# Attention and a four-way selective scan on two images: image 0's front part by itself, image 1's padding and gate moved

**Profiler page.** The page is one execution under the profiler, slowest core; times in us unless marked ns, Lnnn a source line. Parts: engine busy times, 40 slices in busy tenths (PEclk is TensorE's granted clock), DMA queues, the critical chain, the costliest instruction groups (busy, mean ns, idle before and its releaser), DMA issues.

```text
span 148.9 us, 1813 instructions; the slowest of 8 cores (148.1 to 148.9 us)
## 1 busy us (share of the span) xinstructions
PE 128.8 (87%) x556; PEld 67.9 (46%) x556; DVE 122.3 (82%) x134; ACT 86.7 (58%) x166; POOL 96.7 (65%) x57
## 2 busy tenths in 40 slices
PE   7987989998889789987989895998879759999972
PEld 7874634364345234433422432443346314555571
DVE  1171678899999789979999999999799999998312
ACT  3168797996686647795357885455545543450121
POOL 8000000000999995799999769999996999999000
PEclk9999999999999999999999999999999999999997
DMA  2730001499992999987899979999400000100000
GB/s 57 148 132 0 0 0 70 113 121 248 264 303 37 207 234 255 268 281 137 205 265 249 327 156 169 266 248 255 132 0 0 0 2 0 22 0 0 0 0 18
DMA packets 6617, 19.32 MB, mean 130 GB/s; under 512 B 1232, under 2 KB 1616, under 8 KB 6608
## 3 DMA queue, kind: packets, MB, share of 16 engines
q1 hardware_dynamic: 5456, 17.12, 48.5%
q10 hardware_dynamic: 1152, 2.10, 4.0%
HBM read 16.99 MB, written 2.23 MB: 129 GB/s over the span
## 4 chain that ended last, share of the span: by engine, by line
PE 27%; POOL 21%; issue 20%; DVE 12%; ACT 9%; DMA 9%; SPq 0%; DVEq 0%; POOLq 0%; ACTq 0%
POOL state L1079 17%; DMA b_rep<-b_stage 6%; DVE state L1299 6%; PE ps_dec L416 5%; PE ps_y L562 4%; DVE x_in L1288 3%; DMA c_stage<-c_rows 3%; PE ps_u L543 3%; POOL x_in L1087 2%; ACT ps_dec L914 2%; PE ps_y L421 2%; POOL whole L1103 2%; PE ps_w L507 1%; PE ps_u L416 1%; ACT L969 1%
## 5 line engine op out<-in xcount | busy, mean ns | idle before, releaser
L1079 POOL TENSOR_TENSOR state<-state,c_rep 128x1024 f32<-128x1024 f32 x30 | 69.9, 2362 | 33.9 <-DVE state L1299 33.9
L1299 DVE TENSOR_TENSOR_SCAN state<-ps_dec,x_in 128x1024 f32<-128x1024 f32 x30 | 67.9, 2276 | 1.5 <-issue 1.4
L914 ACT ACTIVATE ps_dec<-step,a_neg 128x510 f32<-128x510 f32 x60 | 38.6, 678 | 22.0 <-DVE state L1299 21.5
L562 PE MATMUL ps_y<-state,packed 128*64 128x512 f32 x120 | 29.1, 605 | 6.3 <-POOL state L1079 6.3
L1288 DVE TENSOR_TENSOR x_in<-ps_u,b_rep 128x1024 f32<-128x1024 f32 x23 | 27.6, 1202 | 2.5 <-PE ps_u L543 2.5
L543 PE MATMUL ps_u<-whole,packed 128*128 128x512 f32 x40 | 21.6, 623 | 6.4 <-DVE x_in L1288 6.0
L1087 POOL TENSOR_TENSOR x_in<-du,b_rep 128x1024 f32<-128x1024 f32 x7 | 16.5, 2357 | 6.8 <-ACT du L896 6.8
L421 PEld LDWEIGHTS ps_y<-warm_zero 128*128 128x128 f32 x120 | 15.4, 191 | 6.5 <-issue 6.5
L421 PE MATMUL ps_y<-warm_zero 128*128 128x128 f32 x120 | 15.9, 276 | 0.0
L562 PEld LDWEIGHTS ps_y<-state,packed 128*64 128x64 f32 x120 | 7.3, 136 | 17.8 <-issue 8.6
L543 PEld LDWEIGHTS ps_u<-whole,packed 128*128 128x128 f32 x40 | 6.3, 188 | 18.3 <-issue 17.0
(11 more groups left out here) (176 smaller groups left out, 155.3 us busy)
## 6 DMA issues: line engine op xcount, KB each, us to landing
c_rep<-c_stage SPq DMA_DIRECT2D x16, 512.0 KB, 12.2
b_rep<-b_stage SPq DMA_DIRECT2D x14, 512.0 KB, 10.2
b_stage<-b_rows ACTq DMA_DIRECT2D x4, 256.0 KB, 8.1
c_stage<-c_rows ACTq DMA_DIRECT2D x4, 256.0 KB, 4.9
packed<-in_packed SPq DMA_DIRECT2D x1, 906.5 KB, 6.7
packed<-in_packed SPq DMA_DIRECT2D x1, 129.0 KB, 3.4
xa<-in_x_t SPq DMA_DIRECT2D x2, 64.0 KB, 2.7
out<-ofin SPq DMA_DIRECT2D x2, 64.0 KB, 2.3
```

The lines of the kernel that those rows point to most:

```text
L562: last = mm(ps_y[ROWS * u.q:ROWS * (u.q + 1), :], w("ident2"), state[(n + i) % H_RING][:, m, :], start=False, stop=(u.j == STEPS - 1 and m ...
L914: last = f(into, later(taken), ACT.Exp, scale=a_neg[:, at:at + 1])
L1079: tt(held, held, c_rep[u.k % 2][:, PER * u.j:PER * (u.j + 1), :], ALU.mult).then_inc(products, 1)
L1299: v.tensor_tensor_scan(state[n % H_RING][:, :, :].rearrange("p m t -> p (m t)"), ps_dec[n % 2][:, :], x_in[n % X_RING][:, :, :].rearrange( ...
```

**Timings so far.**

| what | before |
| --- | --- |
| time, median of 3 (lowest to highest) | 150.73 us (150.4 to 151.19) |
| the profiled execution's own time; its span | 150.71 us; 148.9 us |
| busy: TensorE, VectorE, ScalarE, GpSimd | 128.8, 122.3, 86.7, 96.7 us |
| VectorE busy from 0 to 27.7 us | 14.03 us |
| VectorE busy from 27.7 to 56.0 us | 26.83 us |
| GpSimd busy from 27.7 to 56.0 us | 18.00 us |
| DMA share, 27.7 to 56; 56 to 80; 80 to 104 us | 0.84; 0.93; 0.97 |
| image 0's reciprocal root starts, takes | 14.92 us, 0.39 us |
| image 0's padding, last of four copies starts | 16.82 us |
| cap of the first softplus starts | 21.19 us |
| granted TensorE clock, lowest and highest core | 0.992, 1.0 |

**Task.**

```python
def attention(x):                                   # (16, 16, 16, 64)
    theta = x @ w_theta                             # 8 wide
    phi, g = maxpool2x2(x @ w_phi), maxpool2x2(x @ w_g)
    attn = softmax(theta @ phi.T)                   # 256 x 64 for each image
    return x + sigma * ((attn @ g) @ w_o + b_o)

def mamba_mixer(x):                                 # (batch, 256, 64), after rmsnorm
    hs, gate = split(x @ W_in.T, 2)                 # 128 + 128
    hs = silu(causal_depthwise_conv(hs, 4 taps) + conv_b)
    dt_r, Bm, Cm = split(hs @ W_x.T, [16, 32])
    dt = softplus(dt_r @ W_dt.T + b_dt)
    for t in range(256):                            # 128 channels x 16 states
        state = exp(dt[t] * A) * state + dt[t] * Bm[t] * hs[t]
        y[t] = sum_n(state * Cm[t])
    return ((y + hs * Dp) * silu(gate)) @ W_out.T

def reference(x):
    x = attention(x)
    xs = [x, x[:, :, ::-1], x[:, ::-1], x[:, ::-1, ::-1]]          # four directions
    outs = [rmsnorm(d + mamba_mixer(rmsnorm(d))) for d in xs]      # turned back, then
    return layernorm(mean(outs))
```

**Patch.** Image 0 is taken through attention, norm, convolution and SiLU before image 1's attention ends. The softmax is divided on VectorE. The residual's value is written by VectorE and image 1's square by GpSimd. The RMS product goes into the pads, image 0's on VectorE, image 1's on GpSimd. The convolution of the first half goes by direction into two banks. Image 1's gate moves to units 16 to 20 of the loop, as exp, log, exp, a product on VectorE and a turned copy. The C projection and copy of the first half come later; the packed weights are loaded in three pieces, not two.

```diff
         def rms_bank(b):
-            return (w0[:, 0:L], ps_dec[0][:, HALF:HALF + L])[b]
+            return (ps_dec[0][:, HALF:HALF + L], ps_y[:, 0:L])[b]
+        def first_conv(d):
+            return ps_dec[1][:, HALF * d:HALF * d + L]
+        def first_u(d):
+            return u_act[0][:, L * d:L * (d + 1)]
         def b_bank(b, h):
+            return ps_y if b == h == 0 else w0
+        def c_bank(b, h):
             return w1 if b == h == 0 else w0
...
 # sync: loads
-                sp.dma_start(packed[:, FIRST:], a["packed"][:, FIRST:]).then_inc(weights_in, 16)
+                sp.dma_start(packed[:, FIRST:SECOND], a["packed"][:, FIRST:SECOND]).then_inc(conv_weights_in, 16)
+                sp.dma_start(packed[:, SECOND:], a["packed"][:, SECOND:]).then_inc(weights_in, 16)
...
 # tensor
+            def first_conv_direction(d):
+                pe.wait_ge(padded[0], 2 * (d + 1))
+                for pair in range(2):
+                    last = mm(first_conv(d), w_conv[:, pair, :], xpad[0][:, d, 2 * pair:2 * pair + L],
+                              start=(pair == 0), stop=(pair == 1))
+                last.then_inc((conv_first_done, conv_done)[d], 1)
+            def first_step_proj(d):
+                pe.wait_ge((u_first_done, u_done)[d], 1)
+                last = mm(step_bank(0, 0)[:, L * d:L * (d + 1)], w_step[:, :], first_u(d), start=True, stop=True)
...
-            qkv(1)
-            warm(2)
             pe.wait_ge(attn_weights_in, 16)
             scores(0)
+            qkv(1)
+            warm(3)
+            attn_turn(0)
             scores(1)
-            warm(4)
-            attn_turn(0)
-            warm(2)
             attn_out(0)
-            attn_turn(1)
             pe.wait_ge(zeroed, ZEROED)
             mean_square(0)
+            step_weights()
+            warm(2)
+            attn_turn(1)
+            warm(2)
+            pe.wait_ge(conv_weights_ready, 1)
+            first_conv_direction(0)
+            gate_proj(0)
+            first_conv_direction(1)
             attn_out(1)
-            step_weights()
-            warm(4)
-            pe.wait_ge(conv_weights_ready, 1)
-            mean_square(1)
-            gate_proj(0)
-            conv(0, 0)
-            gate_proj(1)
             pe.wait_ge(step_w_ready, 1)
-            step_proj(0, 0)
+            for d in range(2):
+                first_step_proj(d)
             b_first(0)
+            b_proj(0, 0)
             b_first(1)
-            b_proj(0, 0)
-            c_proj(0, 0)
             spread_step(0, 0)
             spread_du(0)
+            mean_square(1)
+            c_proj(0, 0)
             spread_step(0, 1)
+            spread_du(1)
             b_first(2)
-            spread_du(1)
             b_first(3)
             conv(0, 1)
-            pe.wait_ge(step2_done, SPLIT)
+            pe.wait_ge(b_first_done, PER + 1)
...
                 if n == 16:
                     spread_step(3, 0)
+                    gate_proj(1)
...
 # scalar
+            def first_silu(d):
+                act.wait_ge((conv_first_done, conv_done)[d], 1)
+                f(first_u(d), first_conv(d), ACT.Silu, bias=w("conv_b")).then_inc((u_first_done, u_done)[d], 1)
+            def gate_sigmoid(b):
+                act.wait_ge(gate_mm, b + 1)
+                f(gate_sig[:, :], gate_bank(b), ACT.Exp, scale=-1.0).then_inc(gate_exp_done, 1)
+                act.wait_ge(gate_exp_done, 1)
+                f(gate_sig[:, :], gate_sig[:, :], ACT.Ln, bias=1.0).then_inc(gate_log_done, 1)
+                act.wait_ge(gate_log_done, 1)
+                f(gate_sig[:, :], gate_sig[:, :], ACT.Exp, scale=-1.0).then_inc(gate_sig_done, 1)
+            def gate_turned(b):
+                act.wait_ge(gate_done, 2 * b + 1)
+                f(grid(gate[b][:, 1, :]), ordered(gate[b][:, 0, :], 1), ACT.Copy).then_inc(gate_done, 1)
...
             theta_copy(0)
-            theta_copy(1)
             act.wait_ge(attn_weights_in, 16)
             softmax_exp(0)
-            softmax_norm(0)
+            gated_values(0)
+            theta_copy(1)
+            attn_copy(0)
+            act.wait_ge(sigma_b_done, 1)
+            residual(0)
             softmax_exp(1)
-            attn_copy(0)
-            softmax_norm(1)
-            act.wait_ge(sigma_b_done, 1)
             act.wait_ge(zeroed, ZEROED)
-            residual(0)
+            rms_inverse(0)
+            act.preload_act_table_set(SILU)
             attn_copy(1)
-            rms_inverse(0)
-            state_decay()
-            residual(1)
-            rms_inverse(1)
-            act.preload_act_table_set(SILU)
-            conv_silu(0, 0)
+            act.wait_ge(conv_weights_in, 16)
+            first_silu(0)
+            first_silu(1)
             gate_silu(0)
-            gate_silu(1)
             act.preload_act_table_set(EXP_LN)
             softplus_exp(0, 0)
             softplus_log(0, 0)
+            state_decay()
             b_copy(0, 0)
             stage_b(0)
-            c_copy(0, 0)
-            stage_c(0)
             act.wait_ge(weights_ready, 1)
             for n in range(UNITS):
                 decay(n)
+                if n == 0:
+                    rms_inverse(1)
+                    c_copy(0, 0)
+                    stage_c(0)
                 if n == 1:
                     step_copy(0, 0)
+                    step_copy(0, 1)
                     b_first_copy(2)
-                    step_copy(0, 1)
                     b_first_copy(3)
...
                 if n == 17:
                     step_copy(3, 0)
+                    gate_sigmoid(1)
+                if n == 20:
+                    gate_turned(1)
...
 # gpsimd
+            def residual_square(b):
+                pool.wait_ge(x2_done, b + 1)
+                tt(x2sq[b][:, :], x2[b][:, :], x2[b][:, :], ALU.mult).then_inc(x2sq_done, 1)
+            def pad(b):
+                pool.wait_ge(rinv1_done, b + 1)
+                for d in range(2):
+                    tt(grid(xpad[b][0:C, d, 3:3 + L]), ordered(x2[b][0:C, :], d), ordered(ln1[b][0:C, :], d), ALU.mult
+                       ).then_inc(padded[b], 1)
+                    pool.wait_ge(padded[b], 2 * d + 1)
+                    tt(grid(xpad[b][C:, d, 2:2 + L]), ordered(x2[b][C:, :], d), ordered(ln1[b][C:, :], d), ALU.mult
+                       ).then_inc(padded[b], 1)
+                    pool.wait_ge(padded[b], 2 * d + 2)
+            residual_square(1)
+            pad(1)
...
 # vector
+            def softmax_norm(b):
+                dve.wait_ge(esc_done, b + 1)
+                v.reciprocal(erec[b][:, :], esum[b][:, :]).then_inc(erec_done, 1)
+                dve.wait_ge(erec_done, b + 1)
+                v.tensor_tensor(attn[b][:, :, 0:POOLED], attn[b][:, :, 0:POOLED],
+                                erec[b][:, :].unsqueeze(2).broadcast_to((128, CHUNKS, POOLED)), ALU.mult
+                                ).then_inc(attn_done, 1)
+            def residual(b):
+                dve.wait_ge(o_done, b + 1)
+                if b == 0:
+                    dve.wait_ge(x2sq_done, 1)
+                v.tensor_scalar(x2[b][:, :], attn_bank(b)[:, L:2 * L], sigma_b[:, :], None, ALU.add).then_inc(x2_done, 1)
+            def gate_product(b):
+                dve.wait_ge(gate_mm, b + 1)
+                dve.wait_ge(gate_sig_done, 1)
+                v.tensor_tensor(gate[b][:, 0, :], gate_bank(b), gate_sig[:, :], ALU.mult).then_inc(gate_done, 1)
...
             pooling(0)
+            attn_setup()
+            row_max(0)
             pooling(1)
-            row_max(0)
-            attn_setup()
+            softmax_norm(0)
+            conv_setup()
             row_max(1)
-            conv_setup()
+            residual(0)
+            softmax_norm(1)
+            gated_values(1)
+            pad(0)
             first_b_weights()
-            rms(0)
-            pad(0)
-            rms(1)
             step_weights()
-            pad(1)
             setup()
+            residual(1)
             softplus_cap(0, 0)
             first_b_copy(0)
-            first_b_copy(1)
+            second_b_weights()
             softplus_max(0, 0)
             step_times_u(0, 0)
+            decay_weights()
             zero_first_columns(0)
+            first_b_copy(1)
             zero_first_columns(1)
-            second_b_weights()
             scan_input(0)
...
                 if n == 18:
                     gated(0, 1)
+                    gate_product(1)
```

More of the change, by code:

```diff
@@ L66 @@
 FIRST = START["w_in"]
+SECOND = START["b_dt"]
 class Unit:
@@ L146, in build @@
         esum = each("esum", [128, CHUNKS])
-        eln = each("eln", [128, CHUNKS])
         erec = each("erec", [128, CHUNKS])
@@ L152, in build @@
         ln1 = each("ln1", [128, L])
-        xn = each("xn", [128, L])
+        gate_sig = sb("gate_sig", [I, L])
         xpad = each("xpad", [128, 2, PADDED])
@@ L197, in build @@
         attn_weights_in = sem("attn_weights_in")
+        conv_weights_in = sem("conv_weights_in")
```

(106 more changed lines are left out.)

2 lines of the change are left out of this document (removed).

**Effect.** The edit hardly moved the run time (-0.46%).

The kernel with the change takes 149.84 us (median of 20 runs, 149.33 to 151.1) against 150.73 us before (20 runs): ratio 0.9954, 95% interval 0.9933 to 0.9975. It is 0.7 us faster by the ratio and 0.9 us by the medians. The forecast was 2.0 us. Ratios compare runs in which neither die was disturbed.

What follows compares the result with a forecast made beforehand. VectorE was taken to bound the kernel from the first scan on, so an earlier scan start counts: 3.9 - 1.5 - 0.4 = 2.0 us off 150.73 gives 148.7 us, between 147.1 and 150.3 us.

Steps and rivals of the forecast that it cites:

- Image 0 alone makes the first scan 3.9 us earlier: Ahead of the first scan: image 1 out of image 0's way, softplus cap near 17.2 us; scan about 3.9 us before 27.73.
- VectorE will wait for the sigmoid of the second half, and 2.4 us are left: At VectorE's product at 34.49 us: sigmoid only some 2.2 us earlier, so VectorE waits; about 2.4 of 3.9 us left.
- GpSimd's chain comes 1 to 4 us earlier, taken as 2.4, as B's first load no longer competes: GpSimd's first product (37.48 us) through to VectorE's input at 52.77 us: 1 to 4 us earlier, 2.4 taken.
- The strongest other side: C arrives no earlier, GpSimd's chain gives nothing: C rows no earlier, GpSimd's chain gives nothing, gate's 0.4 us and ScalarE waits added: 151.3 us; no separate chance given.
- The gate's product costs 0.4 us on VectorE: In the loop: the gate's product adds 0.4 us on VectorE; its three ScalarE passes fit in slack.
- The padding of image 1 on GpSimd: On GpSimd: it has over 10 us for the padding of image 1; no cost in the sum.

**Why the prediction was wrong in size.**

The kernel became faster, as forecast, but by 0.9 us and not by 2.0. The main cause is the DMA chain of the C rows: they are stored to DRAM and loaded back replicated before GpSimd can multiply the first scans by them. With the change as made, on the slowest core, GpSimd's third product waits until 41.71 us for C's second load, and VectorE's ninth input (the product with B for the ninth unit) starts only 0.98 us earlier than before, although the scans had started 3.48 us earlier. In all 48 cores of the six traces the span ends 96.1 to 96.3 us after that input starts, and in 43 of them the input starts 7.75 to 7.78 us after GpSimd's own input of unit 6, which stands behind the third product. With C's projection and staging moved back ahead of the first decay, and nothing else, the kernel took 148.43 us instead of 149.84, and that input of GpSimd waited for ScalarE and no longer for C on all eight cores. A smaller part may be TensorE's clock: in seven of the 20 executions the slowest core's granted clock was 0.984 to 0.988, and their median was 150.87 us, against 149.68 us for the other 13; no run shows what it cost.

- "Image 0 alone makes the first scan 3.9 us earlier": it was 3.48 us. The reciprocal root was ready at 12.93 us (12.5 estimated), and the cap of the softplus started at 17.80 us (17.2 estimated) instead of 21.19. The mechanism was right and the term 0.4 us too large.
- "VectorE will wait for the sigmoid of the second half, and 2.4 us are left": right. It waited 1.03 us there, and the third scan was 2.36 us earlier. In the change as made that wait cost nothing, since VectorE idled 2.88 us before its ninth input anyway; with C's rows staged early it was still there, at 0.97 us, and that kernel was 2.2 us faster than the kernel before.
- "GpSimd's chain comes 1 to 4 us earlier, taken as 2.4, as B's first load no longer competes": this is the step that failed, and the term measured 0.98 us. C's store was expected at about 24.5 us and issued at 24.91, and it took longer than before. The first product of the slowest core did come 3.0 us earlier, but I priced the chain by the first C load only. The second C load is needed by the third product, and came at 41.71 us. On two other cores, with spans only 0.1 us shorter at most, the first load was the late one: their first products started at 36.94 and 37.00 us, and the third at 41.60 and 41.66. Before the change the third product started at 42.15 us (37.48 and two products of 2.34), so 0.44 us were won there, and 0.52 us more because GpSimd no longer waited for ScalarE's copy behind it: 0.96 of the 0.98 us. And B's first load did compete, at another place: it was issued at 23.36 us and ran while C was being staged, which took 4.8 us instead of 2.6 before the change. C's copy was 0.5 us earlier, its first load was issued 1.7 us later.
- The price of that meeting: the same 256 KB store took 4.8 us beside a 512 KB load, and 2.1 us with that load held back behind it (4.2 to 5.2 and 2.0 to 2.2 us over the eight cores). The Trainium skill, "DMA: Bandwidth & Descriptors", section "Queues, rings and completion order", says that the loads issued by SyncE and the stores issued by ScalarE sit in different rows of the same 16 engines, which take turns between rows packet by packet. By that rule a load in flight slows a store issued beside it, and the two times agree with it; the turns themselves are in no trace here.
- "The strongest other side: C arrives no earlier, GpSimd's chain gives nothing": this was the right place to look. C's first load was issued 1.7 us later than before the change, and the third product started 0.44 us earlier; the wait of ScalarE in the loop and the gate's 0.4 us, the other half of that rival, did not come.
- "The gate's product costs 0.4 us on VectorE": it took 0.42 us at 94.41 us, and 0.36 us of it came back at the input at 106.64 us, whose wait fell from 0.84 to 0.48 us. Net cost below 0.1 us. The padding of image 1 on GpSimd (four passes of 0.72 to 0.74 us from 24.4 us) ended at 27.6 us, well ahead of the first product at 34.44 us, and cost nothing, as said.

That the loss was C's is shown by taking C's loads out of both kernels. With constant rows from an added input put in place early instead of the first half's C, the kernel before took 150.82 us (ratio 0.9981) and the kernel with the change 148.51 us (0.9837). So without the wait for C the change is worth about 2.2 us; with it, 0.7 to 0.9. That 2.2 comes near the forecast of 2.0 is in part luck: the 0.4 us put down for the gate hardly showed, and what limits the stretch once C is in time is not the wait for the sigmoid but ScalarE's copy for GpSimd's input of unit 6, at 42.5 us; what would follow if it moved was not tried.

**What to carry to other kernels.**

When a front part is shortened, list every product that leaves it, not only the one on the path to the first instruction of the loop: here B's rows moved up by 3.6 us and C's by 0.5, and the loop took the slower one. A transfer that starts early can still be in flight when another engine's staging store begins, and so push the more urgent data back; find the second and third use of a slow chain, not only its first, and look at every core, since the slowest one sets the time and it need not wait for the same load as the others. Before reordering a queue, ask whether the bytes or the start are the limit: swapping B's first load with C's lost 0.8 us, and starting C's chain 2.9 us earlier won 1.4.

**What the runs showed of the hardware.**

- A 256 KB store of rows to DRAM took 2.0 to 2.2 us from its issue to the issue of the load that waits for it, over eight cores, with no load in flight; 2.6 us where a 512 KB replicated load of another queue was issued 1.1 us before its end; and 4.2 to 5.2 us where such a load had been issued 1.4 to 1.7 us before the store.
- A 512 KB replicated load took between 4.5 us (C's first with the change, issued when B's had landed) and 17.0 us (the longest C load of the first 60 us in the kernel before). With the two first loads swapped, C's, the first of its crowd, took 7.3 us and B's, 0.6 us behind it, 10.7 us. The same first C load of one execution took 4.5 to 6.6 us on its eight cores. The slices in which such loads began moved 84 to 166 GB/s, the ones after them 210 to 303. Why the first ones are slow no run here shows.
- TensorE idled for 3.15 us up to 39.79 us in the kernel with swapped loads, and its granted clock was 0.50 (1.2 GHz) from 40 to 43 us and 0.95 in the microsecond behind.
- Multiplying two 64x256 operands into a padded buffer took GpSimd 0.72 us and VectorE 0.42 us.
